# An expert layer's rows as one run of 92 blocks, with the inner index on partitions

## What was changed

The hidden layer is computed with the inner index on partitions: four pieces of the first weights are the stationary operand and the turned rows the moving one, so that the hidden values need no transpose, and ScalarE adds the bias in its four relus. VectorE alone reads expert numbers, seven to a word; for each block it copies the first layer's weights with their bias and the second layer's weights with theirs into two buffers each, at a register's address, and TensorE reads only those buffers. The blocks of the four pairs are one sequence of 92: rows are turned three blocks ahead and the hidden layer is two ahead. The preparation of a pair is moved to two pairs ahead (that of pair 1 ahead of the loop), its router and places to the first steps of the pair before it, and the loads of the next pair's rows between the stores of the answers. The transposes of the expert weights are spread between the steps of the first pair's preparation. Cut to its core:

```diff
-        w1e = part("middle", "w1e", E, FH)
-        w2e = part("middle", "w2e", E, FH)
+        w1e = part("middle", "w1e", E, FH + 4)
-        h_tok = part("middle", "h_tok", 2, FH)
-        xt = part("middle", "xt", 2, P)
+        w1s = part("middle", "w1s", 2, FH + 4)
+        w2s = part("middle", "w2s", 2, FH + D)
+        xt = over("xt", "ke", 0, 3, P)
         hT = [over(f"hT{o}", "v_pad", o * FH, FH) for o in range(2)]
-        b_rep = over("b_rep", "headones", 0, E, FH + D)
+        w2e = over("w2e", "headones", 0, E, FH + D)
...
-        tab_pe = sb("tab_pe", [P, 2, MT], I32)
-        tab_dve = sb("tab_dve", [P, 2, MT], I32)
-        idx = sb("idx", [P, 2, 2, NT], U32)
+        tab = sb("tab", [P, 2, 4], I32)
+        idx = sb("idx", [P, PAIRS, 2, NT], U32)
...
+                dve.tensor_scalar(tile_e[:, 0:MT], tile_e[:, 0:MT], E - 1.0, None, ALU.min).then_inc(s2("packing"), 1)
+                dve.wait_ge(s2("packing"), 2 * k + 1)
+                dve.tensor_tensor(eights[:, :, :], tile_e.rearrange("p (a b) -> p a b", a=4), powers[:, :, :], ALU.mult).then_inc(s2("packing"), 1)
+                dve.wait_ge(s2("packing"), 2 * k + 2)
+                dve.tensor_reduce(packed, eights[:, :, :], AX.X, ALU.add).then_inc(s2("packed"), 1)
+                dve.wait_ge(s2("packed"), k + 1)
+                dve.tensor_copy(tab[:, k % 2, :], packed).then_inc(s2("tables"), 1)
...
-            def with_bias(k, j, at):
-                g = MT * k + j
-                dve.wait_ge(s2("h"), g + 1)
+                dve.tensor_reduce(w_ab[:, k, 0, :], first_w, AX.X, ALU.add).then_inc(s2("place"), 1)
+
+            def first_weights(g):
                 if g >= 2:
-                    dve.wait_ge(s2("h_turned"), g - 1)
-                dve.tensor_tensor(h_tok[:, g % 2, :], banks(1 + g % 2), b_rep[:, :, :].rearrange("p e c -> p (e c)")[:, bass.ds(at, FH)], ALU.add)\
-                    .then_inc(s2("h_tok"), 1)
-
-            def answered(k, j, at):
-                g = MT * k + j
+                    dve.wait_ge(s2("hT"), 4 * (g - 1))
+                dve.tensor_copy(w1s[:, g % 2, :], w1e.rearrange("p e f -> p (e f)")[:, bass.ds(expert(g) * (FH + 4), FH + 4)])\
+                    .then_inc(s2("w1s"), 1)
+
+            def second_weights(g):
+                if g >= 2:
+                    dve.wait_ge(s2("os"), g - 1)
+                dve.tensor_copy(w2s[:, g % 2, :], w2e[:, :, :].rearrange("p e f -> p (e f)")[:, bass.ds(expert(g) * (FH + D), FH + D)])\
+                    .then_inc(s2("w2s"), 1)
+
+            def answered(g):
+                k, j = divmod(g, MT)
                 dve.wait_ge(s2("o"), g + 1)
-                if k and j == 0:
-                    dve.wait_ge(s2("os_stored"), 16 * len(CHUNKS) * k)
-                dve.tensor_tensor(os_[:, j, :], banks(6 + g % 2)[:, 0:D],
-                                  b_rep[:, :, :].rearrange("p e c -> p (e c)")[:, bass.ds(at + FH, D)], ALU.add).then_inc(s2("os"), 1)
+                for c, (a, _) in enumerate(CHUNKS):
+                    if k and j == a:
+                        dve.wait_ge(s2(f"os_stored{c}"), 16 * k)
+                dve.tensor_tensor(os_[:, j, :], banks(6 + g % 2)[:, 0:D], w2s[:, g % 2, FH:], ALU.add).then_inc(s2("os"), 1)
 
...
+            held = {}
+
+            def hold(k):
+                dve.wait_ge(s2("tables"), k + 1)
+                held[k] = [dve.value_load(tab[0:1, k % 2, n:n + 1], min_val=0, max_val=8 ** 7 - 1) for n in range(4)]
+
+            def expert(g):
+                k, j = divmod(g, MT)
+                return (held[k][j // 7] // 8 ** (j % 7)) % 8
+
+            hold(0)
+            for g in range(3):
+                first_weights(g)
+            second_weights(0)
+                nxt, far, prev = k + 1, k + 2, k - 1
+                for j in range(MT):
+                    g = MT * k + j
+                    if j == MT - 3 and nxt < PAIRS:
+                        hold(nxt)
+                    if g + 3 < PAIRS * MT:
+                        first_weights(g + 3)
+                    if g + 1 < PAIRS * MT:
+                        second_weights(g + 1)
+                    if nxt < PAIRS:
+                        if j == 1:
+                            route(nxt)
+                        if j == 3:
+                            place(nxt)
...
+                    answered(g)
...
-            def x_turned(k, j):
-                g = MT * k + j
+            def x_turned(g):
                 act.wait_ge(s2("x_turn"), g + 1)
-                if g >= 2:
-                    act.wait_ge(s2("h"), g - 1)
-                act.activation(xt[:, g % 2, :], banks(0)[:, 0:P], ACT.Copy).then_inc(s2("xt"), 1)
-
-            def hidden(k, j):
-                g = MT * k + j
-                act.wait_ge(s2("h_turned"), g + 1)
+                if g >= 3:
+                    act.wait_ge(s2("h"), g - 2)
+                act.activation(xt[:, g % 3, :], banks((0, 3)[g % 2])[:, 0:P], ACT.Copy).then_inc(s2("xt"), 1)
+
+            def hidden(g):
+                act.wait_ge(s2("h"), g + 1)
                 if g >= 2:
                     act.wait_ge(s2("o"), g - 1)
-                act.activation(hT[g % 2][:, :], banks(3), ACT.Relu).then_inc(s2("hT"), 1)
+                for m in range(4):
+                    act.activation(hT[g % 2][:, m * P:(m + 1) * P], banks(1 + g % 2)[:, m * P:(m + 1) * P], ACT.Relu,
+                                   bias=w1s[:, g % 2, FH + m:FH + m + 1]).then_inc(s2("hT"), 1)
+
...
-            def x_turn(k, j):
-                g = MT * k + j
+            def x_turn(g):
+                k, j = divmod(g, MT)
                 for c, (a, _) in enumerate(CHUNKS):
                     if j == a:
                         pe.wait_ge(s2(f"xs{c}"), 16 * (k + 1))
-                if g:
-                    pe.wait_ge(s2("xt"), g)
-                pe.transpose(banks(0)[:, 0:P], xs[:, j, :], ident[:, :]).then_inc(s2("x_turn"), 1)
-
-            def hidden(k, j, at):
-                g = MT * k + j
+                if g >= 2:
+                    pe.wait_ge(s2("xt"), g - 1)
+                pe.transpose(banks((0, 3)[g % 2])[:, 0:P], xs[:, j, :], ident[:, :]).then_inc(s2("x_turn"), 1)
+
+            def hidden(g):
                 pe.wait_ge(s2("xt"), g + 1)
                 if g >= 2:
-                    pe.wait_ge(s2("h_tok"), g - 1)
-                pe.matmul(banks(1 + g % 2), xt[:, g % 2, :], w1e.rearrange("p e f -> p (e f)")[:, bass.ds(at, FH)],
-                          start=True, stop=True).then_inc(s2("h"), 1)
-
-            def h_turn(k, j):
-                g = MT * k + j
-                pe.wait_ge(s2("h_tok"), g + 1)
-                if g:
-                    pe.wait_ge(s2("hT"), g)
+                    pe.wait_ge(s2("hT"), 4 * (g - 1))
+                pe.wait_ge(s2("w1s"), g + 1)
                 for m in range(4):
-                    mm = pe.transpose(banks(3)[:, m * P:(m + 1) * P], h_tok[:, g % 2, m * P:(m + 1) * P], ident[:, :])
-                mm.then_inc(s2("h_turned"), 1)
-
-            def answer(k, j, at):
-                g = MT * k + j
-                pe.wait_ge(s2("hT"), g + 1)
+                    mm = pe.matmul(banks(1 + g % 2)[:, m * P:(m + 1) * P], w1s[:, g % 2, m * P:(m + 1) * P], xt[:, g % 3, :],
+                                   start=True, stop=True)
+                mm.then_inc(s2("h"), 1)
+
+            def answer(g):
+                pe.wait_ge(s2("hT"), 4 * (g + 1))
+                pe.wait_ge(s2("w2s"), g + 1)
                 if g >= 2:
                     pe.wait_ge(s2("os"), g - 1)
                 for m in range(4):
-                    mm = pe.matmul(banks(6 + g % 2)[:, 0:D], hT[g % 2][:, m * P:(m + 1) * P],
-                                   w2e.rearrange("p e f -> p (e f)")[:, bass.ds(at + m * P, D)], start=(m == 0), stop=(m == 3))
+                    mm = pe.matmul(banks(6 + g % 2)[:, 0:D], hT[g % 2][:, m * P:(m + 1) * P], w2s[:, g % 2, m * P:(m + 1) * P],
+                                   start=(m == 0), stop=(m == 3))
                 mm.then_inc(s2("o"), 1)
 
...
+            for n in range(8):
+                memory_z(1, n)
+            gate(1, 0)
+            for n in range(8):
+                memory_answer(1, n)
+            gate(1, 1)
+            turn_merged(1)
+            turn_x3(1)
             pe.wait_ge(s2("e_even"), E)
             pe.wait_ge(s2("e_odd"), E)
+            for g in range(3):
+                x_turn(g)
+            hidden(0)
+            hidden(1)
             for k in range(PAIRS):
+                nxt, far = k + 1, k + 2
+                for j in range(MT):
+                    g = MT * k + j
+                    if g + 3 < PAIRS * MT:
+                        x_turn(g + 3)
+                    if g + 2 < PAIRS * MT:
+                        hidden(g + 2)
+                    if nxt < PAIRS:
+                        if j == 0:
                             route(nxt)
-                        if j == 17:
+                        if j == 2:
```

(169 more changed lines are left out.)

135 lines of the change are left out of this document (37 added, 98 removed).

## The program it belongs to

```python
logits = jnp.einsum('bsd,ed->bse', tgt, Wr) + br
top_v, top_i = jax.lax.top_k(logits, 2)
top_w = jax.nn.softmax(top_v, axis=-1)
router_w = jnp.sum(jax.nn.one_hot(top_i, 8) * top_w[..., None], axis=-2)
h = jax.nn.relu(jnp.einsum('bsd,efd->bsef', tgt, W1) + b1)     # 512 inner values
o = jnp.einsum('bsef,edf->bsed', h, W2) + b2
tgt2 = jnp.einsum('bsed,bse->bsd', o, router_w)
return _layer_norm(tgt + tgt2, gamma, beta)
```

## Baseline

| | us |
|---|---|
| median of 3 runs | 1634.57 (1631.81 to 1635.73) |
| the profiled execution | 1626.97, span 1625.2 |
| TensorE matmul busy | 1154.7 (71%) |
| TensorE weight load busy | 708.0 (44%) |
| VectorE busy | 817.7 (50%) |
| ScalarE busy | 512.9 (32%) |
| GpSimd busy | 211.6 (13%) |

### One profiled run, no edit

The page is one execution under the profiler, slowest core; times in us unless marked ns, Lnnn a source line. Parts: engine busy times, 40 slices in busy tenths (PEclk is TensorE's granted clock), DMA queues, the critical chain, the costliest instruction groups (busy, mean ns, idle before and its releaser), DMA issues. The chain is left out here.

```text
span 1625.2 us, 30504 instructions
## 1 busy us (share of the span) xinstructions
PE 1154.7 (71%) x12569; PEld 708.0 (44%) x12569; DVE 817.7 (50%) x1901; ACT 512.9 (32%) x747; POOL 211.6 (13%) x273
## 2 busy tenths in 40 slices
PE   1695647879858869868779766678439678598580
PEld 1334424465424465434365344424216546366460
DVE  2473256851776841766841853244404428348264
ACT  0332235233345333345334332222113233243130
POOL 4000010000220000310000310011030340611603
PEclk8686668978988978878989976798769889799795
DMA  4210002000002000002000040001121121301311
GB/s 100 65 34 4 2 13 55 28 3 15 1 13 55 27 4 15 0 13 56 27 4 15 1 148 27 14 0 65 39 63 49 48 70 62 106 22 30 111 43 37
DMA packets 61008, 60.38 MB, mean 37 GB/s; under 512 B 12112, under 2 KB 47752, under 8 KB 60808
## 3 DMA queue, kind: packets, MB, share of 16 engines
q1 hardware_dynamic: 56776, 50.04, 10.6%
q0 software_dynamic: 4096, 8.40, 1.7%
HBM read 30.92 MB, written 21.63 MB: 32 GB/s over the span
## 5 line engine op out<-in xcount | busy, mean ns | idle before, releaser
L1313 DVE TENSOR_TENSOR middle<-PS,b_rep 128x512 f32<-128x512 f32 x92 | 63.4, 689 | 132.3 <-PE PS L2527 131.9
L481 POOL TENSOR_TENSOR dzsum<-dzsum,front 128x512 f32<-128x512 f32 x32 | 50.3, 1573 | 566.3 <-DVE front L994 566.3
L1959 PE MATMUL PS<-middle,late_host 128*32 128x512 f32 x960 | 107.8, 601 | 6.2 <-ACT middle L1486 4.2
L2527 PE MATMUL PS<-middle 128*128 x184 | 104.2, 650 | 0.0
L2545 PE MATMUL PS<-middle,hT 128*128 x736 | 99.4, 280 | 0.0
L2545 PEld LDWEIGHTS PS<-middle,hT 128*128 128x128 f32 x736 | 91.5, 195 | 0.3
L1791 ACT ACTIVATE hT<-PS 128x512 f32<-128x512 f32 x92 | 54.6, 594 | 111.7 <-PE PS L2536 111.6
L2520 PE MATMUL PS<-ident,middle 128*128 128x128 f32 x92 | 27.7, 301 | 79.4 <-DMA middle<-xs_d 77.9
L535 POOL DMA_INDIRECT xs_d<-front,idx x48 | 46.3, 964 | 226.4 <-DVEq L1292 212.7
L1908 PE MATMUL PS<-middle 32*32 32x64 f32 (+1 forms) x3072 | 48.1, 221 | 35.8 <-issue 35.8
L2536 PEld LDWEIGHTS PS<-ident,middle 128*128 128x128 f32 x368 | 46.5, 146 | 53.2 <-issue 40.0
(11 more groups left out here) (450 smaller groups left out, 2550.6 us busy)
## 6 DMA issues: line engine op xcount, KB each, us to landing
middle<-v_pad SPq DMA_DIRECT2D x64, 135.0 KB, 3.0
xs_d<-_attn_hidden_states_dram SPq DMA_DIRECT2D x2, 1472.0 KB, 8.9
middle<-xs_d SPq DMA_DIRECT2D x4, 576.0 KB, 6.9
os_d<-middle SPq DMA_DIRECT2D x4, 576.0 KB, 3.6
x_tc<-_attn_hidden_states_dram SPq DMA_DIRECT2D x4, 512.0 KB, 4.0
x_d<-front SPq DMA_DIRECT2D x4, 512.0 KB, 2.9
x2T_d<-xe SPq DMA_DIRECT2D x4, 512.0 KB, 3.7
swaT_d<-front SPq DMA_DIRECT2D x4, 512.0 KB, 2.9
```

What stands on the lines that cost most here:

```text
L481: pool.tensor_tensor(dzsum[:, :], dzsum[:, :], dz[:, t % 2, :], ALU.add).then_inc(s("dzsum"), 1)
L1313: dve.tensor_tensor(h_tok[:, g % 2, :], banks(1 + g % 2), b_rep[:, :, :].rearrange("p e c -> p (e c)")[:, bass.ds(at, FH)], ALU.add)\
L1959: mm = pe.matmul(banks(bank)[DH * c:DH * c + DH], tap_w[:, c, FIRQ[k] + q, :], vs[:, c, b, at:at + L], start=(q == 0), stop=(4 * q + 3 == k))
L2527: pe.matmul(banks(1 + g % 2), xt[:, g % 2, :], w1e.rearrange("p e f -> p (e f)")[:, bass.ds(at, FH)], start=True, stop=True).then_inc(s2(" ...
```

## Forecast, written ahead of the run

Blocks were taken as bound by TensorE, with VectorE close below. The loop takes 206 + 58 + 20 = 284 us in place of about 375; 1635 - 91 + 10 - 5 gives near 1550 us, range 1515 to 1592.

## Measured

The edit saved 2.4% of the run time.

| | before | after |
|---|---|---|
| median, us (runs) | 1633.19 (1629.37 to 1635.73, 4) | 1592.5 (1582.61 to 1599.55, 4) |
| ratio of the times | | 0.976, 95% interval 0.9725 to 0.9794 |
| profiled execution: time, span | 1626.97, 1625.2 | 1593.03, 1591.0 |

What follows compares the result with a forecast made beforehand.

Steps and rivals of the forecast that it cites:

- the closed holes: Between the expert stage's four runs of blocks: three holes of 27 us were expected to close, the larger part of the gain.
- 20 us for stalls: In the loop of 92 blocks: 20 us added because long VectorE pieces and expert-number register arithmetic would stall some blocks.
- 206 us of blocks: In the loop: 92 blocks, each costing TensorE about 2.24 us, 206 us together.
- 58 us of neighbouring work: In the loop: a run's neighbouring work is worth 23 us; two and a half such are left inside, 58 us.
- The block: On TensorE: four transposes of 0.28 us go, hidden layer becomes eight small matmuls; 0.97 + 0.97 + 0.30 = 2.24 us.
- VectorE's copies: Two weight copies per block on VectorE, priced by the old addition; block 0.69 + 0.86 + 0.28 = 1.83 us, below TensorE.
- The small terms: Outside the loop: preparing pair 1 costs about 10 us; expert transposes moved into waits give back about 5.
- The end after the last block: After the loop of 92 blocks: this part was expected to stay as it was.
- The way to slower: In each block: relu, copy, hidden matmuls and answer in one round without overlap, over 4.2 us, kernel 1645 us; slower 0.04.

## Review

### Why the prediction missed the time

The forecast was 1550 us with a range of 1515 to 1592; 1592.5 was measured, against 1633.19 before. The direction and the main cause were right, and one term was far too small: the closed holes gave 76 us, and the blocks inside the pairs took 32 us of it back, mostly by waits for the next pair's router and places.

**The cause of the gain: the holes between pairs are closed.** The prediction expected the three stretches of 27 us, in which the next pair's rows were scattered and loaded, to close because the router and the scatter come a pair earlier. They did: from the last answer of a pair to the first of the next it took 30.7, 30.6 and 24.3 us before and 3.7, 3.7 and 2.3 after, 76 us less. When the scatter alone was made to wait for the current pair's blocks again, the kernel took 1673.09 us beside 1624.99 for the kernel before, and its second stage (from GpSimd's table of block numbers to the end; 508.3 us before, 470.3 after) was 77.6 us longer than in the changed kernel. Without the closed holes the rest of the change would be a loss.

**The step that failed: 20 us for stalls.** The loop was priced as 206 us of blocks, 58 us of neighbouring work and 20 us for "long VectorE pieces and register arithmetic", 284 us in place of about 375 from the first block to the last. It took 325 us (1216 to 1541). The mechanism was named and mis-sized: with the other two terms as forecast, 325 - 206 - 58 leaves 61 us and not 20. The new place of the router is in VectorE's queue between the copies of the weights, as two pieces of 6.0 and 4.5 us, and TensorE has work that waits for them ahead of the next answer (4.2 and 5.8 us), which the sum did not have. Three block intervals at the start of a pair took 24.0, 23.8 and 18.2 us where bare ones (with no other work between them) take 6.5, 46 us more in all.

Leaving out VectorE's part of the router for pairs 1 to 3 shortened the second stage by 30.6 us; cutting the same operations into seven pieces between the blocks, with TensorE's ranks two blocks later and the preparation of the pair after next begun four blocks later, shortened it by 31.8 us, to 1557.5 us for the kernel, and that later preparation alone by 9.6. With the pieces and the later preparation, from the first answer to the last took 284.3 us in place of 316.9, so that the terms for blocks and neighbours together were not far off. So about 32 us of the missing 41 was the order of VectorE's and TensorE's queues. A further part was a wait for the gather: VectorE stood 8.8 us at a weighted sum in the last pair with the blocks behind it, and starting those sums five blocks later made the second stage 9.6 us shorter in the trace, while the times (0.9741 of the kernel before, against 0.976) don't tell the two kernels apart. The two remedies were not tried together, and they needn't add.

**Why the profile before misled here.** There the router's intervals, late in a run, were 16 to 17 us for three blocks too, and the places fell into the hole, where nothing was waiting for VectorE. Taking the 23 us by which a run with neighbouring work was longer than the bare one (79 and 56 us) as the price of a pair's neighbours left the places out and took the overlap of before for granted; in the loop of 92 blocks nothing hides behind a hole. This reading is argued from the two traces; no run tests it by itself.

**The block.** A block bound by TensorE at 2.24 us was forecast in place of 2.4; bare blocks take 2.15 in place of 2.30. The size came out near, but partly by luck. Two bare blocks in a row take 2.3 and 1.9 us: TensorE works back to back in the second, and in the first it waits for the copy, which waits for the relu. The four transposes hold TensorE for 0.44 us when they are put back, but the bare block grows only by 0.2 us, to 2.35 without a gap, and the second stage by 13.4 us (the times by 1.4%), since the rest fills waits that TensorE has without them.

**VectorE's copies** were priced too high, 0.69 and 0.86 us after an addition that reads PSUM; they took 0.43 and 0.49. Register arithmetic for the expert number costs next to nothing in the trace: the 184 copies waited 3 us in all for issue. The Trainium skill (VectorE: DVE Perf Modes, the part on the mode that uses both read ports for one tensor) says that a 32-bit copy within SBUF can run at two elements per cycle, which an operation with two tensors or with PSUM can't. The trace agrees in the main: from the copy of 516 columns to that of 640, 124 more columns cost 56 ns, 0.45 ns each, where the old additions (687 ns for 512 columns, 284 for 128) cost 1.05 ns for each more column.

**The small terms** came out near: 10 us were forecast for preparing pair 1 ahead of the loop and 10.2 measured between the first scatter and the first answer; 5 us back for the spread transposes of the expert weights, and 6.3 measured up to the first scatter. No run changed either alone, so that these times have these causes is not shown. The end after the last block was to stay, and came out at 49.8 us for 47.9.

**The way to slower** (relu, copy, matmuls and answer as one round, at over 4.2 us a block) did not come about: the round is there in every second bare block, but over two buffers, and the blocks take 2.15 us on average.

### What to carry to other kernels

Work that is moved out of a hole goes to a queue; look which engine's queue that is and what stands behind it, and price it as the time from one fed block to the next, not as busy time. An engine that feeds TensorE with copies must not do a chain of dependent small operations in one piece: the same operations cut into pieces of 1 to 2 us between the copies, with TensorE's waiting work moved later to match, made the second stage 32 us shorter here (9.6 us of it by the later preparation alone), nearly as much as the change itself had gained there (38 us). Where an operation waits for a transfer, put it where the transfer has landed after the change, since a faster loop comes to it sooner.

### What the runs showed of the hardware

- A wait of TensorE costs more than its length. After 4.2 us idle, the eight matmuls of an answer that take 1.06 us among bare blocks took 2.05; six matmuls behind the 5.8 us wait took 4.67 us where six later in the same loop took 2.93. The granted clock was 0.72 on average over the 24 us at a pair's start, between its two levels of 1.2 and 2.4 GHz, and 1.00 (2.4 GHz) over bare blocks. With the router cut into pieces the eight matmuls behind the ranks took 1.14 us.
- GpSimd's issue of an indirect DMA mostly took 0.94 to 0.97 us when no copy ran on VectorE; beside VectorE's copies of weights single ones took 1.26, 1.20 and 1.17. Over all 64 gathers the mean went from 946 to 980 ns. The longest, a scatter of 1.95 us, stood beside a VectorE operation on 1024 columns that was no copy, so which operations delay it is not settled here. The Trainium skill (SBUF — State Buffer, the section on two separate sides) says that a fast copy of VectorE locks GpSimd out of a shared port, so that it can't write descriptors, and its part on the bandwidth-pool intuition gives about 620 ns for such a DMA alone and about 3100 ns beside a copy. The trace agrees in direction; it shows the issue and not the whole DMA, and the delay of a gather's issue is far smaller.
